# Attention layers: the last two weighings of a layer write the scores' banks, and projections and high parts come in another order

## The diff under test

Three things are changed together.

1. The last two tiles of each layer (g % 8 of 6 and 7) are weighed into the first bank of the score tile `ps_s[g % 2]`, which no later tile of that layer scores into; their weighing has no wait on `out_read`. The scores of the first two tiles of the next layer wait for it instead. The very last weighing is also split: the high probabilities times the low values go to a bank of their own first (`last_lo`), and VectorE adds them to the residual while the other products run.
2. The projections come in another order, and the last two of a layer (LATE = 2) stand behind its first scores, in place of the last one: V3 and Q1 of layers 1 and 2, both halves of Q1 in layer 0. X3 comes one place earlier. On ScalarE the first exponential stands ahead of these last two high parts, on VectorE the first mask does. The two halves of the first turn wait each for the last projection in its own bank only.
3. At a layer's end ScalarE makes the high parts of the next layer's first two projections ahead of the norm of the tile before, not behind it.

```diff
@@ -192,11 +192,12 @@
     for w, qc in zip(weights, QC):
         q0, q1 = ([("Q", h, m) for m in range(qc)] for h in range(2))
         k0, k1 = ([("K", h, 0)] * (not w.folded) for h in range(2))
-        order.append([("X", 0), ("X", 1), ("X", 2)] + q0 + k0 + [("V", 0), ("V", 1), ("X", 3), ("V", 2)] + k1 + q1 + [("V", 3)])
-
-    order[0] = [("V", 1), ("X", 3), ("V", 2), ("Q", 1, 0), ("Q", 1, 1), ("V", 3)]
+        order.append([("X", 0), ("X", 1), ("X", 2)] + q0 + k0 + [("V", 0), ("X", 3), ("V", 1)] + k1 + [("V", 2), ("V", 3)] + q1)
+
+    order[0] = [("V", 1), ("X", 3), ("V", 2), ("V", 3), ("Q", 1, 0), ("Q", 1, 1)]
     base = [sum(len(o) for o in order[:l]) for l in range(L + 1)]
     EARLY = 2
+    LATE = 2
 
     def place(l, kind):
 
@@ -243,11 +244,21 @@
 
             return ring[(base[l] + i + (l == 0)) % RING]
 
+        last_lo = ps_s[(L * T - 1) % 2][:, HALF:HALF + D]
+
+        def taken_by(l, h):
+
+            return base[l] + max(i + 1 for i in range(len(order[l])) if (base[l] + i + (l == 0)) % RING == h + 1)
+
+        def out_bank(g):
+
+            return ps_s[g % 2][:, 0:HALF] if g % T >= T - 2 else ps_o[:]
+
 ...
@@ -355,9 +366,11 @@
 
             direction.scalar(act)
             for l in range(L):
-                for i in range(EARLY if l else 0, len(order[l])):
+                for i in range(EARLY if l else 0, len(order[l]) - LATE):
                     high(l, i)
                 exps(l * T)
+                for i in range(len(order[l]) - LATE, len(order[l])):
+                    high(l, i)
                 p_high(l * T)
                 exps(l * T + 1)
                 end = (l + 1) * T
@@ -366,10 +379,10 @@
                         p_high(g + 1)
                     if g + 2 < end:
                         exps(g + 2)
+                    if g >= end - EARLY and l + 1 < L:
+                        high(l + 1, g - end + EARLY)
                     if g > l * T:
                         normalise(g - 1)
-                    if g >= end - EARLY and l + 1 < L:
-                        high(l + 1, g - end + EARLY)
 
         @block.tensor
         def _(pe):
@@ -434,6 +447,9 @@
                 if g >= 2:
 
                     pe.wait_ge(bias_used, g - 1)
+                if l > 0 and t < 2:
+
+                    pe.wait_ge(out_read, g - 1)
                 q = slice(t * P, (t + 1) * P)
                 for h in range(2):
                     ks = slice(h * HALF, (h + 1) * HALF)
@@ -443,12 +459,11 @@
                 mm.then_inc(score_full, 1)
 
             def turn(g):
-                if g % T == 0:
-
-                    pe.wait_ge(proj_lo, base[g // T + 1])
-
                 pe.wait_ge(exp_done, g + 1)
                 for h in range(2):
+                    if g % T == 0:
+
+                        pe.wait_ge(proj_lo, taken_by(g // T, h))
                     if g > 0:
                         pe.wait_ge(prob_low, 2 * (g - 1) + h + 1)
                     for k in range(h * T // 2, (h + 1) * T // 2):
@@ -457,16 +472,29 @@
 
             def weigh(g):
 
-                if g > 0:
+
+                out = out_bank(g)
+                if g % T == 0:
+                    pe.wait_ge(proj_lo, base[g // T + 1])
+                    if g > 0:
+                        pe.wait_ge(out_read, g - 2)
+                elif g % T < T - 2:
                     pe.wait_ge(out_read, g)
-                for k in range(T):
+                for k in range(T if g < G - 1 else 0):
                     if k % (T // 2) == 0:
                         pe.wait_ge(prob_high, 2 * g + 2 * k // T + 1)
-                    pe.matmul(ps_o[:], prob_hi[g % 2][:, k, :], v_both[:, k, :], start=(k == 0), stop=False)
+                    pe.matmul(out, prob_hi[g % 2][:, k, :], v_both[:, k, :], start=(k == 0), stop=False)
+                for part, to in ((v_lo, last_lo), (v_hi, out[:, 0:D])) if g == G - 1 else ():
+                    for k in range(T):
+                        if k % (T // 2) == 0:
+                            pe.wait_ge(prob_high, 2 * g + 2 * k // T + 1)
+                        mm = pe.matmul(to, prob_hi[g % 2][:, k, :], part[:, k, :], start=(k == 0), stop=(part is v_lo and k == T - 1))
+                    if part is v_lo:
+                        mm.then_inc(last_lo_full, 1)
                 for k in range(T):
                     if k % (T // 2) == 0:
                         pe.wait_ge(prob_low, 2 * g + 2 * k // T + 1)
-                    mm = pe.matmul(ps_o[:, 0:D], prob_lo[g % 2][:, k, :], v_hi[:, k, :], start=False, stop=(k == T - 1))
+                    mm = pe.matmul(out[:, 0:D], prob_lo[g % 2][:, k, :], v_hi[:, k, :], start=False, stop=(k == T - 1))
                 mm.then_inc(out_full, 1)
 
             direction.tensor(pe)
@@ -474,10 +502,11 @@
             pe.wait_ge(direction.out_read, T - 1)
             for l in range(L):
                 first, end = l * T, (l + 1) * T
-                for i in range(EARLY if l else 0, len(order[l]) - 1):
+                for i in range(EARLY if l else 0, len(order[l]) - LATE):
                     fill(l, i)
                 scores(first)
-                fill(l, len(order[l]) - 1)
+                for i in range(len(order[l]) - LATE, len(order[l])):
+                    fill(l, i)
                 scores(first + 1)
                 turn(first)
                 for g in range(first, end):
@@ -558,10 +587,18 @@
                 if g >= 2:
 
                     dve.wait_ge(normed, normed_by(g - 2))
-                dve.wait_ge(out_full, g + 1)
-                dve.scalar_tensor_tensor(y[g % 2][:], ps_o[:, D:2 * D], iv, xs[l % 2][:, t, :], ALU.mult, ALU.add).then_inc(out_part, 1)
+                out = out_bank(g)
+                out_lo = out[:, D:2 * D]
+                if g == G - 1:
+                    out_lo = last_lo
+                    dve.wait_ge(last_lo_full, 1)
+                else:
+                    dve.wait_ge(out_full, g + 1)
+                dve.scalar_tensor_tensor(y[g % 2][:], out_lo, iv, xs[l % 2][:, t, :], ALU.mult, ALU.add).then_inc(out_part, 1)
                 dve.wait_ge(out_part, g + 1)
-                dve.scalar_tensor_tensor(y[g % 2][:], ps_o[:, 0:D], iv, y[g % 2][:], ALU.mult, ALU.add).then_inc(out_read, 1)
+                if g == G - 1:
+                    dve.wait_ge(out_full, g + 1)
+                dve.scalar_tensor_tensor(y[g % 2][:], out[:, 0:D], iv, y[g % 2][:], ALU.mult, ALU.add).then_inc(out_read, 1)
 
             def statistics(g):
                 dve.wait_ge(out_read, g + 1)
@@ -587,10 +624,11 @@
 
             for l in range(L):
                 first, end = l * T, (l + 1) * T
-                for i in range(EARLY + 1 if l else 0, len(order[l]) - 1):
+                for i in range(EARLY + 1 if l else 0, len(order[l]) - LATE):
                     low(l, i)
                 shift(first)
-                low(l, len(order[l]) - 1)
+                for i in range(len(order[l]) - LATE, len(order[l])):
+                    low(l, i)
                 shift(first + 1)
                 p_low(first)
                 for g in range(first, end):
```

More of the change, by code:

```diff
@@ L244, in bank @@
             return ring[(base[l] + i + (l == 0)) % RING]
+        last_lo = ps_s[(L * T - 1) % 2][:, HALF:HALF + D]
[3 more added lines that the diff above has]
+            return ps_s[g % 2][:, 0:HALF] if g % T >= T - 2 else ps_o[:]
         names = ("proj_full proj_hi proj_lo score_full bias_used turned exp_done prob_high prob_low "
-                 "out_full out_part out_read has_key_made inv_made stats_part stats_done rstd_part rstd_done normed new_part "
+                 "out_full out_part last_lo_full out_read has_key_made inv_made stats_part stats_done rstd_part rstd_done normed new_part "
                  "new_done res_biased last_part last_done")
         (proj_full, proj_hi, proj_lo, score_full, bias_used, turned, exp_done, prob_high, prob_low,
-         out_full, out_part, out_read, has_key_made, inv_made, stats_part, stats_done, rstd_part, rstd_done, normed, new_part,
+         out_full, out_part, last_lo_full, out_read, has_key_made, inv_made, stats_part, stats_done, rstd_part, rstd_done, normed, new_part,
          new_done, res_biased, last_part, last_done) = (sem(n) for n in names.split())
```

## What the kernel has to compute

```python
def attention(x, adj, Wq, bq, Wk, bk, Wv, gamma, beta):     # x: 1024 x 256
    q, k, v = x @ Wq + bq, x @ Wk + bk, x @ Wv
    s = where(adj == 0, -BIG, q @ k.T * scale)               # 1024 x 1024
    p = softmax(s, axis=-1)
    return layernorm(x + p @ v) * gamma + beta               # p is 0 on rows without a key
x = attention(x, adj, ...)       # layer 0: Wo folded into Wv, Wk into Wq, so k = x; a bias bo is added
x = attention(x, adj, ...)       # layer 1: heads of width 128
x = attention(x, adj, ...)       # layer 2, then out
```

## Baseline

| what | value |
|---|---|
| time, median of 3 runs | 471.41 us (470.88 to 471.57) |
| profiled execution: its own time | 470.73 us |
| its span on the slowest core | 469.0 us (cores: 466.8 to 469.0) |
| mean granted TensorE clock of the cores | 0.993 to 0.999 |
| TensorE busy (PE) | 435.8 us, 93% of the span |
| VectorE (DVE) / ScalarE (ACT) / GpSimd (POOL) busy | 363.1 / 278.2 / 123.6 us |
| chain of waits: share of PE, DVE, ACT, POOL | 64%, 15%, 10%, 2% |

### Its profile

How to read it: one execution, slowest core, us unless ns; L and a number is a source line. 1 busy time by engine, 2 the same in 40 slices (tenths; PEclk the granted TensorE clock), 3 DMA queues, 4 the chain that set the end, 5 groups by cost and what they waited for, 6 DMA issues and landing times.

```text
span 469.0 us, 9352 instructions; the slowest of 8 cores (466.8 to 469.0 us)
## 1 busy us (share of the span) xinstructions
PE 435.8 (93%) x3600; PEld 374.9 (80%) x3600; DVE 363.1 (77%) x755; ACT 278.2 (59%) x472; POOL 123.6 (26%) x223
## 2 busy tenths in 40 slices
PE   7897999999999999999999999999989999899993
PEld 6685778788788778798989988888877788778882
DVE  5768998998999977966766786577765888757883
ACT  3328899888988887537173653634534645346451
POOL 2120532022022101130002765034450055401554
PEclk9999999999999999999999999999999999999998
DMA  7499410110129311522052305200000000000010
GB/s 201 142 222 203 111 37 11 47 46 3 46 52 245 77 31 39 153 85 89 2 171 88 128 9 73 64 0 1 0 1 0 2 0 1 1 1 3 22 35 34
DMA packets 18828, 29.06 MB, mean 62 GB/s; under 512 B 3544, under 2 KB 13152, under 8 KB 18784
## 3 DMA queue, kind: packets, MB, share of 16 engines
q1 hardware_dynamic: 18768, 28.46, 23.6%
q10 hardware_dynamic: 16, 0.00, 0.0%
HBM read 21.11 MB, written 1.05 MB: 47 GB/s over the span
## 4 chain that ended last, share of the span: by engine, by line
PE 64%; DVE 15%; ACT 10%; DMA 4%; issue 4%; POOL 2%; SPq 0%; DVEq 0%; POOLq 0%; ACTq 0%
PE att_ps_o L465 9%; PE heads_ps_t L1581 7%; PE heads_ps_o L1595 6%; PE att_ps_o L469 4%; PE att_ps_t L455 4%; PE heads_ps_s L1555 4%; DVE heads_score L1669 3%; PE att_ps_s L378 3%; PE att_ps_s L380 3%; PE att_ps_s L379 3%; ACT heads_prob L1492 2%; DMA dir_adj_sb<-adj_turned 2%; DMA proj_w_raw<-L_gnn_wk 1%; DMA q_stack<-mask 1%; ACT heads_probT L1498 1%
## 5 line engine op out<-in xcount | busy, mean ns | idle before, releaser
L1669 DVE CUSTOM_DVE_ANT_0 heads_score<-heads_ps_s,bias_bias 128x1024 f32<-128x1024 f32 x64 | 77.8, 1216 | 9.7 <-PE heads_ps_s L1555 9.7
L1492 ACT ACTIVATE heads_prob<-heads_score,heads_row_min 128x1024 f32<-128x1024 f32 x64 | 73.5, 1149 | 19.4 <-DVE heads_row_min L1669 18.0
L1581 PEld LDWEIGHTS heads_ps_t<-ident,heads_prob 128*128 128x128 f32 x512 | 57.9, 140 | 23.0 <-ACT heads_prob L1492 10.7
L1581 PE MATMUL heads_ps_t<-ident,heads_prob 128*128 128x128 f32 x512 | 68.3, 276 | 7.5 <-ACT heads_probT L1498 2.6
L347 ACT ACTIVATE att_prob_hi<-att_ps_t 128x512 fp32r<-128x512 f32 x48 | 26.1, 596 | 48.8 <-PE att_ps_t L455 48.8
L465 PE MATMUL att_ps_o<-v_both,att_prob_hi 128*128 128x512 f32 x192 | 50.9, 407 | 3.0 <-DVE att_y L564 3.0
L1001 POOL TENSOR_TENSOR bias_bias<-bias_bias,bias_edges 128x1024 f32<-128x1024 f32 x8 | 19.1, 2392 | 110.5 <-DVE bias_bias L987 110.5
L1555 PE MATMUL heads_ps_s<-k_stack,q_stack 96*128 96x512 f32 x128 | 44.9, 433 | 2.5 <-DVE mask L1141 1.6
L1675 DVE COPY heads_probT<-heads_ps_t 128x512 f32<-128x512 f32 x64 | 43.9, 687 | 0.3 <-PE heads_ps_t L1581 0.2
L465 PEld LDWEIGHTS att_ps_o<-v_both,att_prob_hi 128*128 128x128 f32 x192 | 34.3, 189 | 10.8 <-DVE att_y L564 3.9
L1498 ACT ACTIVATE heads_probT<-heads_ps_t 128x512 f32<-128x512 f32 x64 | 37.4, 584 | 3.3 <-PE heads_ps_t L1581 3.2
(11 more groups left out here) (320 smaller groups left out, 1055.4 us busy)
## 6 DMA issues: line engine op xcount, KB each, us to landing
bias_bias<-adj SPq DMA_DIRECT2D x8, 512.0 KB, 4.1
mask<-adj SPq DMA_DIRECT2D x4, 1024.0 KB, 6.2
dir_adj_sb<-adj_turned SPq DMA_DIRECT2D x8, 512.0 KB, 3.8
k_stack<-mask SPq DMA_DIRECT2D x12, 256.0 KB, 5.7
q_stack<-mask SPq DMA_DIRECT2D x6, 384.0 KB, 7.4
mask<-L_gnn_w SPq DMA_DIRECT2D x2, 1024.0 KB, 10.1
x_a<-x SPq DMA_DIRECT2D x4, 256.0 KB, 4.9
out<-x_a SPq DMA_DIRECT2D x8, 128.0 KB, 1.9
```

Source lines behind the costliest of these rows:

```text
L1492: act.activation(prob[n % 2][:], score[n % 3][:], ACT.Exp, bias=row_min[n % 3][:], scale=-1.0, accum_out=sums[g % 3][:, h:h + 1]).then_inc ...
L1581: mm = pe.transpose(bank("turn", n, k)[:, c * P:(c + 1) * P], prob[n % 2][:, at:at + P], ident[:])
L1669: dve.tensor_tensor_reduce(score[n % 3][:], ps_s[n % 2][:], bias.bias[g % 2][:], 1.0, 3.0e38, ALU.add, ALU.min, row_min[n % 3][:]).then_in ...
```

## Expected

TensorE was taken as the bound in the attention layers, with only idle time to win: passages 3.6, layer 0's beginning 0.4 and end 1.2 sum to 5.2 us, from 471.4 to 466.2 us, range 464.4 to 468.6 us.

## Measured

Faster: a run takes 1.6% less time than it did.

| what | before | after |
|---|---|---|
| time, median | 471.49 us (470.88 to 472.82, 4 runs) | 463.85 us (463.66 to 465.28, 4 runs) |
| ratio | | 0.984, 95% interval 0.981 to 0.987 |
| span of the profiled execution, slowest core | 469.0 us | 462.2 us |
| TensorE busy | 435.8 us (93%) | 434.8 us (94%) |

What follows compares the result with a forecast made beforehand.

Steps and rivals of the forecast that it cites:

- the waits at the end of a layer: Where layers meet: the 0.76 us bank wait and 0.54 us low-part wait go; with restarts 1.8 us per passage, 3.6 in all.
- the end of the kernel: Last weighing and read: over 2 us saved on TensorE and VectorE, but GpSimd's affine lets only 1.2 us reach the end.
- the ramp into a layer: First mask, exponential and turn of a layer: earlier first exponential and later second mask taken as even, no gain.
- the first layer's beginning: Small gap at layer 0's first turn: about 0.4 of the 0.48 us TensorE idle time won.
- The cover that the prediction expected: In the passages: the shifted order gives X3's split one projection more of cover; no separate size given.
- The strongest way to the other side: Delayed second mask and exponential in three layers: TensorE idles about 2 us more per ramp, 472.5 us; chance of slower 0.04.

## Review

### Why the prediction missed, and what it had right

The forecast was 466.2 us, 5.2 us faster; measured were 463.85 us, 7.6 us faster, of which 7.16 us can be placed in the attention layers. The direction, the waits at the end of a layer and the end of the kernel were right; the ramp into a layer was put at nothing and the first layer's beginning too low, and the range (464.4 to 468.6 us) did not reach the result.

**The main cause** of the measured gain: TensorE, the bound of this part, hardly waits any more where two layers meet. The two passages went from 29.66 and 29.91 us to 27.21 and 27.19 us, 5.2 us together, at the same matmul work; TensorE's idle time in the windows around them fell from 2.70 and 2.86 us to 0.73 and 0.70 us, and the two longest waits taken away, 0.76 and 0.54 us, each saved another 0.23 or 0.24 us of restart. The Trainium skill, page "Perfetto Trace Analysis", section "Optimizing Tensor Performance", says that independent groups of matmuls should rotate through different PSUM banks so that one is read out under the next. The trace agrees: with a bank of its own the second of the last two weighings lost its wait of 0.76 us.

**Waits at the end of a layer: right.** The bank wait (0.76 us) and the wait for a low part whose high part stood behind a norm on ScalarE (0.54 us) were both said to go, and with their restarts to give 1.8 us in each passage. The stretch from the last turn to the next layer's first scores, with the moved query projection's 1.37 us taken out of before, became 1.80 us shorter in the first passage and 2.10 us in the second. The second had one wait more, 0.15 us for a low part in front of a value projection, which went with its restart. The cover that the prediction expected from the earlier turning of the last tokens (X3) counted for little: with the old order of projections put back this stretch lost 0.08 and 0.03 us. The waits depend on each other: with the single bank put back alone the passages lost 0.93 and 0.94 us, with the norm put back ahead alone 1.64 and 1.98 us, and with the projections put back alone 0.72 and 0.65 us. These losses add to 3.3 and 3.6 us, more than the 2.45 and 2.72 us that all three gained, because one wait partly hides the next: with the norm ahead and the banks free the query projection waits 1.58 us, where before it waited 0.54 us behind the bank wait.

**The ramp "as even": the step that failed.** The prediction held that behind the first scores of a layer an earlier first exponential and a later second mask cancel. They do not: the ramp to the first weighing took 9.46 and 9.44 us, against 10.11 and 10.06 us before with the same projections counted in, 0.65 and 0.62 us less. With only the exponential put back behind the high parts, and both projections left late, it took 10.19 and 10.17 us, so the gain does not come without the early exponential; whether it would come with one projection late was not run. The first turn hangs on this exponential, and its 1.2 us now run while TensorE still has two projections and the second scores to do; the later mask leaves one wait of 0.44 us at the second turn, where there had been waits of 0.47 and 0.49 us, one at each of the first two turns. This step was worth 1.3 us.

**Layer 0's beginning: 0.77 us, not 0.4.** The 0.48 us of idle time from which this was taken was counted from 298.00 us on, when the wait had already begun: the first turn's whole wait is 0.59 us, and its restart comes on top. What stood in front of the exponential was not read either. That was a load of ScalarE's table, 1.28 us, behind the last high part (295.80 to 297.08 us); without it the exponential could have started at 295.80 us and not at 297.09 us, 1.3 us earlier, which is more than the wait. This is worked out from the rows; no run moved the load alone. With the exponential ahead of the last two high parts the load starts while ScalarE waits for the mask (at 289.13 us, 3.4 us ahead of the exponential), and the wait of the first turn (0.59 us and its restart) is gone. With the exponential put back, the load was back in the way and the stretch was 10.38 us, against 9.69 us with the change and 10.46 us before.

**The end of the kernel: right, 1.19 us for 1.2.** Counted from the last turn, VectorE's last statistics are done 2.5 us earlier (7.94 us against 10.48 us), but GpSimd's affine of the tile before ends only 0.5 us earlier (9.41 us against 9.93 us) and holds the last norm's constants, which now start as that affine ends. Without the split of the last weighing the end came only 0.2 us later.

**The strongest way to the other side**, 2 us more of idle time in each ramp for 472.5 us (three times 2 us on 466.2 us are 472.2 us), did not happen: the ramps got shorter. Of the missing 2.0 us in the attention part 1.3 us are the ramps, 0.4 us the beginning and 0.3 us the second passage. The remaining 0.5 us between 7.16 us and the difference of the medians are not placed; the parts ahead of attention start it anywhere between 286 and 289 us from core to core in either kernel.

### What to carry to other kernels

Where an in-order engine serves two streams, ask of each pair of neighbours which one the bound engine waits for: moving a norm behind a high part and a high part behind an exponential changed no work; put back alone, the first cost 1.6 to 2.0 us and the second 0.7 us per passage, the extra bank 0.9 us. Remove waits at one place together, since the second hides behind the first, and price what is left by the chain through the other engines rather than by the idle figure of the bound one alone. At the end of a kernel follow the slowest side engine before counting time saved on the others.

### What the runs showed that was not expected

A table load is issued with the exponential that needs it but does not share its wait for data: with nothing ahead of it, the load ran at 289.13 us and the exponential waited on until 292.53 us; with the exponential put back behind two high parts, the same 1.28 us ran straight before it, from 296.32 us, and the first turn waited for the exponential. Taking a wait of 0.76 us away shortened the distance between two weighings by 0.99 us (4.27 to 3.28 us), so about 0.2 us of restart belong to such a wait, though the matmuls behind it took no longer.
